# Centred rows in the attention stage and row factors in the logits of the slot stage of a vision tower

## Chip, cores and metric

One core of a Trainium2 chip runs the whole program. The metric is the device time of one execution in microseconds (us). TensorE (PE in the profile) does the matrix products and transposes, VectorE (DVE) and ScalarE (ACT) the element work, GpSimd (POOL) small copies, and SyncE (SP) issues nearly all DMA transfers.

## What is computed

64 images of 224 x 224 are cut into 196 patches each, embedded to D = 192 features, and passed through one layer of sigmoid attention with 12 heads and one soft mixture of 64 experts ("slots"), with a layer norm after each. All arithmetic is fp32.

```python
h = patches @ Wp.T + bp                                 # 64 x 196 x 192
h = layernorm(h + attention(h))                         # eps 1e-5
xn = h * rsqrt(mean(h * h) + 1e-5) * norm_w             # rms norm
tok = xn / max(|xn|, 1e-5)
sl = slots / max(|slots|, 1e-5) * scale                 # 64 slots
logits = einsum('sd,btd->bst', sl, tok)
dispatch, combine = softmax(logits, over t), softmax(logits, over s)
y = einsum('btd,bst->bsd', xn, dispatch)
y = fc2(gelu(fc1(y)))                                   # own weights for each slot
h = layernorm(h + einsum('bsd,bst->btd', y, combine))
```

The slot stage works on the rows after the first layer norm. Per token, layer norm, rms norm and the unit length together are one subtraction of the mean and one factor.

## The kernel before

The work is in pairs of images (32 pairs), rows of 98 tokens on partitions, four tiles of 98 x 192 per pair. The order on every engine is written out by hand, with semaphores between the engines; there is no scheduler. There are four stages.

**Attention** (pairs 0 to 31). TensorE computes embedding, q, k, v, scores, attention and output projection; ScalarE the sigmoids. VectorE works for pair n while TensorE is in pair n + 1: `residual` adds the bias and fills `rt` (the residual rows, two buffers), `row_moments` takes mean and variance, `weighted_rows` forms (row - mean) * norm_w into `ut` (L1172), `row_squares` sums its squares. Only then come `v_out` (L1129) and `q_out` (L1137, L1142) of the pair ahead, and TensorE's `qk` (L483) waits for `v_out`: its second of three products for the first half, the third for the second half. SP stores `rt` to `r_dram` (L338) as soon as `residual` has been done, and behind that issues the load of a later pair's pixels (L319), which the products of L466 read.

**Factors.** The moments of all rows are kept in tables. `roots` (ScalarE, L908 to L910) and `factors` (VectorE, from L1221) turn them into a scale `gs` and an offset `gb = -mean * gs` for each row: once for pairs 0 to 28 within the last attention pair, once for the last three pairs within step 5 and 6 of the slot stage.

**Slot stage.** A software pipeline with one step per pair. Step n has, on each engine and in this order (the number in brackets is how many pairs behind the step the work is):

- TensorE: `weights_transposed` (3; L704, L710), `logits` (1; L685), `y_transposed` (4; L728, L729), `h_transposed` (0; L672, eight transposes), `slot_inputs` (3; L720), `logit_rows` (1; L694).
- ScalarE: `exp_slots` (2; L955), `comb_out` (3; L966), `yT_out` (4; L979, L982), `hT2_out` (0; L949, twice), `exp_tokens` (1; L962), `y_out` (3; L975), `normalise` (-1; L940, twice).
- VectorE: `dispatch_rows` (3; L1293), `token_sum` (2; L1285), `logits_out` (1; L1254, L1258), `over_slots` (2; L1274 to L1278), `normalise` (-1; L1239, twice), `slot_max` (1; L1263, L1267).

`normalise` reads the raw rows `rin`, loaded from `r_dram` by SP (L359) into four buffers, and writes `h1s`, again four buffers: image 0 of the pair on ScalarE, image 1 on VectorE. `h_transposed` and `slot_inputs` read `h1s`. The logits come out of PSUM in `logits_out`, one instruction that multiplies by a tile of ones and takes the maximum over tokens. SP also loads the weights of the first four slot pairs in this stage. Steps 8 to 27 are a hardware loop of four steps per turn, the others are written out.

**Experts and end.** 32 slot pairs, each with 2 x 1152 KB of weights from DRAM, then the combination with the residual rows read again from `r_dram`, the last layer norm, and the output.

Of the kernel before, what the change touches and what calls it, by code (L numbers as in the profile page):

```python
# [27 lines left out]
NS, F = 64, 768  # L28
# [33 lines left out]
def at(n):  # L62
    return At(n, n // 2, n % 2)
# [14 lines left out]
TABLE_OPS = 5  # L78
# [64 lines left out]
def vit_tower(nc, x, wp, bp, attn_bias, wqk, wqk_lo, bqk, masks, wv, wv_lo, bv, wo, wo_lo, bo, slots, scale, w1, b1, w2, b2,  # L143
              norm_w, norm_c, norm_y, ident_d, out):

    r_dram = nc.dram_tensor("residual_rows", (IMG2, TP, 4 * D), F32, kind="Internal").ap()
    y2_dram = nc.dram_tensor("slot_outputs", (NPAIR, 2, NB, D), F32, kind="Internal").ap()

    with ExitStack() as ctx:
# [62 lines left out]
        rin = [p2.take(TP, 4, D) for _ in range(RING)]  # L212
        h1s = [p2.take(TP, 2, TT, D) for _ in range(RING)]
        hT2 = [p2.take(KP, 2, KT, NTOK) for _ in range(2)]
        ones = p2.take(128, NTOK)
# [56 lines left out]
        r_in = [sem(f"r_in{u}") for u in range(RING)]  # L272
        rq_in = [sem(f"rq_in{u}") for u in range(RING)]
        ones_set, dg_ready = sem("ones_set"), sem("dg_ready")
        gs_ready = sem("gs_ready")
        h1_ready = [sem("h1_ready0"), sem("h1_ready1")]
# [37 lines left out]
        def _(sp):  # L314
# [21 lines left out]
            def store_r(p):  # L336
                sp.wait_ge(r_ready, 2 * p.n + 2)
# [15 lines left out]
            def load_r(p):  # L353

                if later(p, RING):
                    for s in h1_ready:
                        sp.wait_ge(s, p.n - RING + 1)
                sp.wait_ge(r_out[p.par], 16 * (p.n // 2 + 1))
                sp.dma_start(rin[p.ring].rearrange("p n d -> p (n d)"),  # L359
                             r_dram[bass.ds(p.n, 1)].rearrange("a p n -> (a p) n")).then_inc(r_in[p.ring], 16)  # L360
# [26 lines left out]
            for n in range(IMG2 - 4, IMG2 - 1):  # L387
                store_r(at(n))
            for u in range(RING):
                load_r(ringed(0, u))  # L390
            store_r(at(IMG2 - 1))
            for n in range(RING, NPAIR):
                load_r(ringed(0, n))
                if n == 6:
                    sp.wait_ge(kept, 2 * IMG2)
                k = n // 3 - 2
                if n % 3 == 0 and 0 <= k < 2 * RING:
                    (load_w1, load_w2)[k % 2](ringed(0, k // 2))
# [46 lines left out]
        def _(pe):  # L445
# [157 lines left out]
            def slots_transposed():  # L603
# [3 lines left out]
                last.then_inc(slT_done, 1)  # L607

# [52 lines left out]
            def h_transposed(p):  # L661
                if not later(p, 1):
                    pe.wait_ge(sig_done, 12 * IMG2)
                for s in h1_ready:
                    pe.wait_ge(s, p.n + 1)
# [793 lines left out]
```

## Time and profile before

| | |
|---|---|
| runs of the kernel before | 1244.92, 1261.57 and 1305.94 us, median 1261.57 |
| the profiled execution | 1245.24 us, of which the span from first to last instruction is 1243.4 |
| mean granted clock of TensorE | 0.985 |
| busy share | PE 95%, PEld 65%, ACT 55%, DVE 39%, POOL 8% |
| DMA | 161.56 MB, mean 130 GB/s |
| attention | from the start to 826 us |
| slot stage | 826 to 967 us |
| experts | 967 to about 1143 us |

Busy shares are averages over stages with different limits; what bounds a stage is read from that stage alone. A row in brackets says how long the engine had been idle before and what released it.

### The profile page before, as it was taken

The numbers are of one execution on the slowest core, as the hardware profiler recorded it, in microseconds if no ns is written. First come the engines' busy times: TensorE is split into PE (matmuls) and PEld (weight loads), VectorE is DVE, ScalarE is ACT, GpSimd is POOL, SyncE is SP. The second block draws the span as 40 slices with busy tenths as digits, with TensorE's granted clock in tenths as the row PEclk, the third lists the DMA queues.
The fourth block names the chain that finished last, engine by engine and source line by source line (L and its number), as shares of the span: only waits on it lengthen the run. The fifth ranks groups of instructions, "written<-read, shape, count | busy, mean of one in ns | idle before, by whom it ended". The sixth has DMA issues, their size and how long they took to land.

```text
span 1243.4 us, 32330 instructions
## 1 busy us (share of the span) xinstructions
PE 1183.4 (95%) x12430; PEld 804.3 (65%) x12430; DVE 487.7 (39%) x1685; ACT 687.5 (55%) x1232; POOL 97.1 (8%) x236
## 2 busy tenths in 40 slices
PE   7899999999999999999999999998999998989996
PEld 4576667666766676667666766675666455556764
DVE  1124322432243224322432243357888122222665
ACT  1455545554555455545554555668999422223576
POOL 1000000000000000000000000000000111110663
PEclk7899999999999999999999999998999999999998
DMA  6112111211121112111211120024451799997696
GB/s 187 39 51 83 63 48 48 83 63 48 48 86 59 48 48 84 61 48 48 87 58 48 48 87 21 11 89 173 155 190 31 277 422 421 422 422 305 209 273 202
DMA packets 50598, 161.56 MB, mean 130 GB/s; under 512 B 6038, under 2 KB 28480, under 8 KB 38400
## 3 DMA queue, kind: packets, MB, share of 16 engines
q1 hardware_dynamic: 37568, 151.41, 33.4%
q10 hardware_dynamic: 12992, 9.64, 2.5%
q8 instruction: 25, 0.41, 0.1%
q14 instruction: 13, 0.11, 0.0%
HBM read 138.61 MB, written 22.41 MB: 130 GB/s over the span
## 4 chain that ended last, share of the span: by engine, by line
PE 73%; ACT 11%; DMA 9%; issue 3%; ACTq 2%; SPq 1%; DVE 1%; POOL 0%; DVEq 0%; POOLq 0%
PE psum L539 13%; PE psum L466 10%; DMA slot_outputs<-arena 8%; PE psum L555 7%; PE psum L483 6%; PE psum L476 5%; ACT arena L1037 4%; PE psum L487 4%; PE psum L520 4%; PE psum L595 3%; PE psum L570 3%; PE psum L783 2%; PE psum L599 2%; PE psum L525 2%; PE psum L757 2%
## 5 line engine op out<-in xcount | busy, mean ns | idle before, releaser
L856 ACT ACTIVATE arena<-psum,arena 98x784 f32<-98x784 f32 x384 | 329.9, 912 | 275.1 <-PE psum L539 275.1
L539 PE MATMUL psum<-arena 32*98 32x196 f32 x3072 | 177.5, 344 | 6.4 <-ACT arena L856 6.4
L1153 DVE TENSOR_TENSOR arena<-psum,arena 98x384 f32<-98x384 f32 x64 | 32.7, 552 | 371.7 <-PE psum L599 371.7
L539 PEld LDWEIGHTS psum<-arena 32*98 32x98 f32 x3072 | 114.8, 159 | 66.4 <-issue 56.7
L466 PE MATMUL psum<-arena 128*128 128x392 f32 x384 | 137.0, 505 | 0.8 <-DVE arena L1137 0.8
L466 PEld LDWEIGHTS psum<-arena 128*128 128x128 f32 x384 | 70.9, 191 | 56.7 <-issue 10.6
L555 PE MATMUL psum<-arena 98*32 98x196 f32 x2048 | 98.4, 331 | 0.0
L1137 DVE TENSOR_SCALAR arena<-psum,arena 64x392 f32<-64x392 f32 x64 | 43.4, 678 | 103.4 <-PE psum L487 102.9
L783 PE MATMUL psum<-arena 128*64 128x192 f32 x768 | 69.4, 328 | 12.5 <-issue 9.6
L483 PE MATMUL psum<-arena 128*128 128x392 f32 x192 | 73.5, 518 | 6.7 <-DVE arena L1129 6.7
L555 PEld LDWEIGHTS psum<-arena 98*32 98x32 f32 x2048 | 60.0, 109 | 30.5 <-issue 16.2
L783 PEld LDWEIGHTS psum<-arena 128*64 128x64 f32 x768 | 57.3, 136 | 32.2 <-issue 28.7
L476 PE MATMUL psum<-arena 128*64 128x196 f32 x768 | 72.5, 338 | 0.7 <-ACT arena L863 0.7
L872 ACT ACTIVATE arena<-psum,arena 64x392 f32<-64x392 f32 x64 | 37.4, 584 | 64.7 <-PE psum L487 64.3
L1072 POOL COPY arena<-arena 98x8 f32 x32 | 10.1, 316 | 743.2 <-DVE arena L1165 743.2
L1011 ACT ACTIVATE arena<-arena 128x768 f32<-128x768 f32 x32 | 27.0, 845 | 69.8 <-DVE arena L1339 69.8
L476 PEld LDWEIGHTS psum<-arena 128*64 128x64 f32 x768 | 52.4, 138 | 18.2 <-issue 8.2
L1348 DVE COPY arena<-psum 128x192 f32<-128x192 f32 x32 | 11.5, 358 | 122.3 <-DMA slot_outputs<-arena 108.0
L1129 DVE TENSOR_TENSOR arena<-psum,arena 98x384 f32<-98x384 f32 x64 | 32.7, 553 | 60.3 <-PE psum L525 36.3
L483 PEld LDWEIGHTS psum<-arena 128*128 128x128 f32 x192 | 34.2, 191 | 33.6 <-issue 8.8
L1005 ACT ACTIVATE arena<-psum 128x768 f32<-128x768 f32 x32 | 26.0, 812 | 54.0 <-PE psum L764 53.9
L1037 ACT ACTIVATE arena<-psum,arena 98x192 f32<-98x192 f32 x128 | 54.4, 504 | 0.6 <-ACT arena L1037 0.5
(126 smaller groups left out, 1803.4 us busy)
## 6 DMA issues: line engine op xcount, KB each, us to landing
arena<-in_w SPq DMA_DIRECT2D x64, 1152.0 KB, 11.5
arena<-in_x SPq DMA_DIRECT2D x31, 1176.0 KB, 5.2
arena<-residual_rows SPq DMA_DIRECT2D x64, 294.0 KB
residual_rows<-arena SPq DMA_DIRECT2D x32, 294.0 KB
out<-arena ACTq DMA_DIRECT2D x32, 294.0 KB
slot_outputs<-arena SPq DMA_DIRECT2D x32, 96.0 KB, 11.1
arena<-slot_outputs SPq DMA_DIRECT2D x64, 48.0 KB, 3.9
arena<-in_x SPq DMA_DIRECT2D x2, 588.0 KB, 4.7
```

The lines of the kernel that those rows point to most:

```text
L466: last = mm(ps_g[1][:, 0:TWO], wp_s[:, k, 0:MAIN], xs[p.par][:, k].rearrange("p i n -> p (i n)"), start=k == 0, stop=k == PK - 1)
L476: last = mm(ps_g[1][64 * i:64 * i + 64, 0:NTOK], wp_s[:, k, MAIN:D], xs[p.par][:, k, i, :], start=k == 0, stop=k == PK - 1)
L483: return mm(ps_g[g][:, 0:TWO], wqk_s[:, 128 * m:128 * m + 128], hM[p.par], start=True, stop=False)
L487: return mm(ps_g[g][:, i * NTOK:(i + 1) * NTOK], wqk_l[rows, 128 * m:128 * m + 128], hL[p.par][rows, :], start=False, stop=stop)
L520: mm(rows_of(g)[:, t, :], hM[p.par][:, cols(i, t)], wv_s, start=t == 0, stop=False)
L539: last = mm(ps_sc[0:TP, c, t * NTOK:(t + 1) * NTOK], k_s[rows, cols(i, t)], qm[p.par][g][rows, i * NTOK:(i + 1) * NTOK], start=True, stop= ...
L555: last = mm(ps_g[3][32 * c:32 * c + 32, i * NTOK:(i + 1) * NTOK], v_pair(p, i, c, a, t), sigM[i][:, c, a, t, :], start=a == 0 and t == 0, ...
L783: last = mm(bank(6)[64 * s:64 * s + 64, 0:D], hidT[j.par][:, k, 64 * s:64 * s + 64], w2_s[j.ring][:, s, k, :], start=k == 0, stop=k == FK - 1)
L856: fn(dst.rearrange("p a t n -> p a (t n)"), ps_sc[0:TP, strips, 0:TWO], ACT.Sigmoid, bias=abias, scale=float(D) ** -0.5).then_inc(sig_done, 1)
L872: last = fn(ks[p.par][1][64 * c:64 * c + 64], ps_g[1][64:128, 0:TWO], ACT.Identity, bias=bqk_c[64:128, 2:3])
L1037: last = fn(ob[i.ring][:, t, :], summed(i, t), ACT.Identity, bias=nm4[i.ring][:, t:t + 1], scale=rs4[i.ring][:, t:t + 1])
L1137: last = v.tensor_scalar(qm[p.par][2][64 * e:64 * e + 64], ps_g[1][0:64, 0:TWO], bqk_c[0:64, 2:3], mask_c[0:64, e:e + 1], ALU.add, ALU.mult)
```

## The change

`weighted_rows` becomes two instructions on all four tiles: the mean is subtracted in `rt` itself, then the product with norm_w goes to `ut`. SP stores `rt` only after the subtraction (`c_ready`), so `r_dram` holds centred rows. The slot stage no longer has `normalise`: `h_transposed` and `slot_inputs` read the loaded rows `rin` (now eight buffers, no `h1s`), and the one factor per token is applied in `logits_out`, whose tile of ones is replaced by a tile of factors along tokens. These tiles lie in `comb`, where the combine weights of the same pair are written later. To get there, the table `gs` is transposed on TensorE (pairs 0 to 28), copied by VectorE, written to DRAM by SP and read back, broadcast over 64 partitions; for the last three pairs the table is written to DRAM element by element. `dispatch_rows` takes `gb = 1 / rms` as its factor. The hardware loop of the slot stage is gone: all steps are written out.

```diff
+ROWS = 8
+FIRST = 4
-TABLE_OPS = 5
+TABLE_OPS = 4
 def route(engine, step, first=-1):
-    for n in range(first, 2 * RING):
+    for n in range(first, NPAIR + 4):
         step(Step(n // RING, n % RING))
-    with engine.Fori(2, NPAIR // RING - 1) as i:
-        for u in range(RING):
-            step(Step(i, u))
-    for u in range(RING + 4):
-        step(Step(NPAIR // RING - 1, u))
...
             def store_r(p):
-                sp.wait_ge(r_ready, 2 * p.n + 2)
+                sp.wait_ge(c_ready, p.n + 1)
...
+            def load_r(n):
+                if n >= ROWS:
+                    sp.wait_ge(y_done, n - ROWS + 1)
+                sp.wait_ge(r_out[n % 2], 16 * (n // 2 + 1))
+                sp.dma_start(rin[n % ROWS].rearrange("p n d -> p (n d)"), r_dram[n]).then_inc(r_in[n % ROWS], 16)
+
+            def load_factors(part, first, last):
+                rows = g_dram[4 * first:4 * last, :].rearrange("(n u t) p -> u n (t p)", u=2, t=TT)
+                for u in range(2):
+                    sp.dma_start(comb[NS * u:NS * u + NS, first:last, :],
+                                 rows[u].unsqueeze(0).to_broadcast([NS, last - first, NTOK])).then_inc(g_in[part], 16)
...
+            sp.wait_ge(gsT_ready, 1)
+            sp.dma_start(g_dram[0:4 * EARLY, :], gsT[0:4 * EARLY, :]).then_inc(g_out, 16)
+            sp.wait_ge(g_out, 16)
+            sp.wait_ge(tokL_done, IMG2)
+            load_factors(0, 0, FIRST)
+            load_factors(1, FIRST, EARLY)
...
+                if n == 2 * ROWS:
+                    sp.wait_ge(gs_ready, 2)
+                    sp.dma_start(g_dram[4 * EARLY:, :].rearrange("c p -> p c"), gs[:, 4 * EARLY:], allow_slow_non_contiguous=True).then_inc(g_out, 16)
+                    sp.wait_ge(g_out, 32)
+                    load_factors(2, EARLY, IMG2)
...
+                pe.wait_ge(gs_ready, 1)
+                tr(ps_g[1][0:4 * EARLY, 2 * NS:2 * NS + TP], gs[:, 0:4 * EARLY], ident[0:TP, 0:TP]).then_inc(gsT_done, 1)
...
             def h_transposed(p):
-                for s in h1_ready:
-                    pe.wait_ge(s, p.n + 1)
+                pe.wait_ge(r_in[p.n % ROWS], 16 * (p.n // ROWS + 1))
...
             def weighted_rows(p):
-                for n in range(4):
-                    last = v.scalar_tensor_tensor(out=ut[:, n, :], in0=rt[p.par][:, n, :],
-                                                  scalar=mvt[p.par][:, n, 0:1], in1=nw_b,
-                                                  op0=ALU.subtract, op1=ALU.mult)
-                last.then_inc(u_ready, 1)
+                v.tensor_tensor(rt[p.par], rt[p.par], mvt[p.par][:, :, 0:1].to_broadcast([TP, 4, D]), ALU.subtract
+                                ).then_inc(c_ready, 1)
+                dve.wait_ge(c_ready, p.n + 1)
+                v.tensor_tensor(ut, rt[p.par], nw_b.unsqueeze(1).to_broadcast([TP, 4, D]), ALU.mult
+                                ).then_inc(u_ready, 1)
...
-                v.tensor_tensor_reduce(out=zs[p.par], in0=bank(2)[:, 0:NTOK], in1=ones, scale=1.0,
+                v.tensor_tensor_reduce(out=zs[p.par], in0=bank(2)[:, 0:NTOK], in1=comb[:, p.n, :], scale=1.0,
```

ScalarE, one step of the slot stage after the tables of the last pairs (step 6); L940 is `normalise`. Before:

```order
L955 ACTIVATE arena<-arena 98x256
L966 ACTIVATE arena<-psum 128x196
L979 ACTIVATE arena<-psum,arena 128x128
L982 ACTIVATE arena<-psum,arena 64x128 x2
L949 ACTIVATE arena<-psum 96x392 x2
L962 ACTIVATE arena<-arena 128x196
L975 ACTIVATE arena<-psum,arena 128x192
L940 ACTIVATE arena<-arena 98x192 x2
```

The same step after the change (L960 is `exp_slots`, L954 `hT2_out`, L981 `y_out`):

```order
L960 ACTIVATE arena<-arena 98x256
L972 ACTIVATE arena<-psum 128x196
L985 ACTIVATE arena<-psum,arena 128x128
L988 ACTIVATE arena<-psum,arena 64x128 x2
L954 ACTIVATE arena<-psum 96x392 x2
L967 ACTIVATE arena<-arena 128x196
L981 ACTIVATE arena<-psum,arena 128x192
```

The two instructions at the end of the step are gone; nothing else has moved.

VectorE, an attention pair from the moments to the squares. Before (L1172 is `weighted_rows`):

```order
L1160 BN_STATS arena<-arena 98x6 x4
L1165 BN_AGGR arena<-arena 98x2 x4
L1172 SCALAR_TENSOR_TENSOR arena<-arena 98x192 x4
L1181 ISA arena<-arena 98x192
```

And after the change (L1175 and L1178 are `weighted_rows`):

```order
L1164 BN_STATS arena<-arena 98x6 x4
L1169 BN_AGGR arena<-arena 98x2 x4
L1175 TENSOR_TENSOR arena<-arena 98x768
L1178 TENSOR_TENSOR arena<-arena 98x768
L1185 ISA arena<-arena 98x192
```

Four instructions of 192 elements have become two of 768 at the same place.

SP, from the last stores of the attention stage on. Before:

```order
L338 DMA residual_rows<-arena 98x768 x3
L359 DMA arena<-residual_rows 98x768 x4
L338 DMA residual_rows<-arena 98x768
L359 DMA arena<-residual_rows 98x768 x3
L366 DMA arena<-in_w1 128x2304
```

And after the change, where L396 writes the transposed factors and L362 reads them back, broadcast:

```order
L337 DMA residual_rows<-arena 98x768 x2
L357 DMA arena<-residual_rows 98x768 x8
L337 DMA residual_rows<-arena 98x768
L396 DMA row_factors<-arena 116x98
L362 DMA arena<-row_factors 64x4x196 x2
L362 DMA arena<-row_factors 64x25x196 x2
L337 DMA residual_rows<-arena 98x768
L357 DMA arena<-residual_rows 98x768 x2
L369 DMA arena<-in_w1 128x2304
```

Eight loads of rows now stand ahead of the store of pair 30, and the five transfers of factors ahead of the store of pair 31.

## Rows read from the trace of the kernel before

**Rows 1.** The page's first line: the span.

```profile
span 1243.4 us, 32330 instructions
```

**Rows 2.** Busy us (x instructions) by stretch: PE, PEld, DVE, ACT, POOL; PEclk, DMA, GB/s.

```profile
856.00:862.00 6.00, 6.00 (x34) 3.99 (x33) 3.96 (x18) 4.05 (x13) 0.00 (x0) 0.52 0.31 105
```
```profile
880.00:910.00 30.00, 27.55 (x246) 18.58 (x244) 24.59 (x93) 29.70 (x92) 0.00 (x0) 1.00 0.52 179
...
1000.00:1100.00 100.00, 91.58 (x812) 55.22 (x810) 21.34 (x34) 28.98 (x35) 13.38 (x36) 1.00 1.02 422
```

**Rows 3.** Timeline of ScalarE, one step of the slot stage (start, length, what).

```profile
888.52 0.41 ACT L955 ACTIVATE arena<-arena 98x256 f32<-98x256 f32 x1
...
889.04 0.36 ACT L979 ACTIVATE arena<-psum,arena 128x128 f32 x1
...
890.06 0.88 ACT L949 ACTIVATE arena<-psum 96x392 f32<-96x392 f32 x2
...
891.57 0.98 ACT L940 ACTIVATE arena<-arena 98x192 f32<-98x192 f32 x2
892.45 0.41 ACT L955 ACTIVATE arena<-arena 98x256 f32<-98x256 f32 x1
```

**Rows 4.** Timeline of TensorE: a turn without a wait, and a steady step.

```profile
848.08 0.27 PE L729 MATMUL psum<-arena 128*64 128x128 f32 x1
848.19 0.84 PE L672 MATMUL psum<-arena 98*96 98x98 f32 x8
```
```profile
888.68 0.88 PE L672 MATMUL psum<-arena 98*96 98x98 f32 x8 [0.31 <-ACT arena L940]
...
891.03 0.89 PE L685 MATMUL psum<-arena 96*64 96x196 f32 x8
...
892.02 0.27 PE L729 MATMUL psum<-arena 128*64 128x128 f32 x1
```

**Rows 5.** Timeline of VectorE in the same step.

```profile
890.71 0.67 DVE L1239 TENSOR_SCALAR arena<-arena 98x192 f32<-98x192 f32 x2 [0.61 <-PE psum L720]
```

**Rows 6.** Timelines of an attention pair: VectorE, then TensorE, then SP.

```profile
518.52 1.41 DVE L1172 SCALAR_TENSOR_TENSOR arena<-arena 98x192 f32<-98x192 f32 x4
...
521.75 1.02 DVE L1129 TENSOR_TENSOR arena<-psum,arena 98x384 f32<-98x384 f32 x2 [0.59 <-PE psum L525]
```
```profile
522.49 2.24 PE L483 MATMUL psum<-arena 128*128 128x392 f32 x6
```
```profile
528.49 4.23 PE L466 MATMUL psum<-arena 128*128 128x392 f32 x12
```
```profile
518.74 0.34 SPq L319 DMA_DIRECT2D arena<-in_x  x1
```

**Rows 7.** Timeline of VectorE: a two-input instruction of 768 elements, in the experts' stage.

```profile
974.61 0.96 DVE L1339 TENSOR_TENSOR arena<-psum,arena 128x768 f32<-128x768 f32 x1 [11.41 <-PE psum L773]
```

**Rows 8.** Timeline of TensorE: the transposes of steps 0, 6, 7 and 31.

```profile
826.05 0.88 PE L672 MATMUL psum<-arena 98*96 98x98 f32 x8
```
```profile
855.03 1.54 PE L672 MATMUL psum<-arena 98*96 98x98 f32 x8 [0.36 <-ACT arena L940]
...
861.31 1.04 PE L672 MATMUL psum<-arena 98*96 98x98 f32 x8
```
```profile
955.42 0.88 PE L672 MATMUL psum<-arena 98*96 98x98 f32 x8 [0.31 <-ACT arena L940]
```

**Rows 9.** Timelines at the seam: the slots' transposes, the first logits out of PSUM.

```profile
818.84 0.32 PE L606 MATMUL psum<-arena 64*96 64x64 f32 x2
```
```profile
832.08 0.36 DVE L1254 CUSTOM_DVE_ANT_0 arena<-psum,arena 128x196 f32<-128x196 f32 x1 [0.31 <-PE psum L685]
```

**Rows 10.** DMA: a queue of short packets (packets, MB, busy share), issues with their landing.

```profile
q10 hardware_dynamic: 12992, 9.64, 2.5%
```
```profile
arena<-in_x SPq DMA_DIRECT2D x31, 1176.0 KB, 5.2
...
arena<-in_bp SPq DMA_DIRECT2D x1, 1.0 KB, 5.4
```

More of the change, by code:

```diff
@@ L211, in vit_tower @@
         p2 = Layout(arena, work_at)
-        rin = [p2.take(TP, 4, D) for _ in range(RING)]
-        h1s = [p2.take(TP, 2, TT, D) for _ in range(RING)]
+        rin = [p2.take(TP, 4, D) for _ in range(ROWS)]
+        gsT = p2.take(128, TP)
         hT2 = [p2.take(KP, 2, KT, NTOK) for _ in range(2)]
-        ones = p2.take(128, NTOK)
         zs = [p2.take(128, NTOK) for _ in range(2)]
@@ L929, in _ @@
             step(at(IMG2 - 1), next_too=False)
-            def normalise(p):
-                if isinstance(p.n, int) and p.n in (0, EARLY):
-                    act.wait_ge(gs_ready, 1 + p.n // EARLY)
-                act.wait_ge(r_in[p.ring], 16 * (p.turn + 1))
-                if later(p, 4):
-                    act.wait_ge(y_done, p.n - 3)
-                for t in range(TT):
-                    row = bass.ds(4 * p.n + t, 1)
-                    last = fn(h1s[p.ring][:, 0, t, :], rin[p.ring][:, t, :], ACT.Identity, bias=gb[:, row],
-                              scale=gs[:, row])
-                last.then_inc(h1_ready[0], 1)
             def hT2_out(p):
@@ L1221, in factors @@
                 v.reciprocal(rstd[:, c], tmp[:, c])
-                table(v.reciprocal(gs[:, c], rms[:, c]), n + 1)
-                table(v.tensor_tensor(nrm[:, c], ssu[:, c], gs[:, c], ALU.mult), n + 2)
+                table(v.reciprocal(gb[:, c], rms[:, c]), n + 1)
+                table(v.tensor_tensor(nrm[:, c], ssu[:, c], gb[:, c], ALU.mult), n + 2)
                 table(v.tensor_scalar(nrm[:, c], nrm[:, c], EPS, None, ALU.max), n + 3)
                 table(v.reciprocal(tmp[:, c], nrm[:, c]), n + 4)
-                table(v.tensor_tensor(gs[:, c], gs[:, c], tmp[:, c], ALU.mult), n + 5)
-                v.scalar_tensor_tensor(out=gb[:, c], in0=mv[:, c, 0], scalar=-1.0, in1=gs[:, c], op0=ALU.mult,
-                                       op1=ALU.mult).then_inc(gs_ready, 1)
+                v.tensor_tensor(gs[:, c], gb[:, c], tmp[:, c], ALU.mult).then_inc(gs_ready, 1)
                 dve.wait_ge(gs_ready, build + 1)
-            def normalise(p):
-                dve.wait_ge(r_in[p.ring], 16 * (p.turn + 1))
-                if later(p, 4):
-                    dve.wait_ge(y_done, p.n - 3)
-                for t in range(TT):
-                    row = bass.ds(4 * p.n + TT + t, 1)
-                    last = v.tensor_scalar(h1s[p.ring][:, 1, t, :], rin[p.ring][:, TT + t, :],
-                                           gs[:, row], gb[:, row], ALU.mult, ALU.add)
-                last.then_inc(h1_ready[1], 1)
             def logits_waits(p):
                 dve.wait_ge(lg_done, p.n + 1)
-                if not later(p, 1):
-                    dve.wait_ge(ones_set, 1)
+                if p.n in (0, FIRST, EARLY):
+                    dve.wait_ge(g_in[(0, FIRST, EARLY).index(p.n)], 32)
                 if later(p, 2):
@@ L1299, in dve_step @@
                                    (2, over_slots),
-                                   (-1, normalise), (1, slot_max)):
+                                   (1, slot_max)):
                     if s.has(lag):
```

50 lines of the change are left out of this document (25 added, 25 removed).

## The prediction

> **What bounds the kernel now.** I first read the busy times by stretch [rows 2]. In the steady part of the slot stage ScalarE is busy for 29.70 of 30 us, VectorE for 24.59. With the experts the DMA share is 1.02 at 422 GB/s, so that stage moves as a whole with the moment at which the slot stage ends. In attention the timelines show TensorE's products without a bracket, and VectorE waiting for it ahead of `v_out` [rows 6]: only TensorE's own work counts there. The change touches the attention stage (VectorE and SP), the seam, and the slot stage.
>
> Then the timelines of one steady step. ScalarE starts `exp_slots` at 888.52 and again at 892.45, a period of 3.93 us without a gap; `normalise` holds it from 891.57 to 892.45, 0.88 us [rows 3]. TensorE waits 0.31 us ahead of its transposes, and the releaser is that very `normalise` (L940) [rows 4]. VectorE waits 0.61 us for TensorE in each step, ahead of its own `normalise`, whose two instructions take 0.67 us [rows 5]. So ScalarE bounds the steady steps, with TensorE close behind it.
>
> **What is removed from a steady step.** ScalarE: 3.93 - 0.88 = 3.05 us remain. VectorE: 3.93 - 0.61 - 0.67 = 2.65 us. TensorE: nothing is removed but the wait. Its step runs from 888.68 to the start of L729 at 892.02, 3.34 us, and where nothing is waited for the next transposes start 0.11 us after L729 (848.08 and 848.19): 3.45 us [rows 4]. TensorE becomes the bound. The period lies between 3.45 (no wait left) and 3.93 (another wait takes the place of this one). I take 3.50: close to the lower end, since ScalarE has 0.4 us to spare, but not on it, because one loop of hand-overs is nearly as long. It goes through `logits` and `y_transposed` (from the start of L685 at 891.03 to the end of L729 at 892.29, 1.26 us) [rows 4], then ScalarE's `yT_out` (L979 at 889.04 to L949 at 890.06, 1.02) and `hT2_out` (0.88) [rows 3], and back to the next `logits`: 3.16 us, so some 0.3 us of slack for its hand-overs.
>
> Steps 7 to 31 are 24 periods, from 861.31 to 955.42, 94.1 us [rows 8]. At 3.50 they are 84.0 us. **Term 1: -10.1 us** (between -11.3 and 0).
>
> **The first steps.** Steps 0 to 7 take 35.3 us (826.05 to 861.31) [rows 8]. Here VectorE also does the last pair's residual work and ScalarE loads tables and takes the roots of the last pairs. VectorE, on which the first steps wait, loses three times its `normalise` (0.6 us of each step's time) and gains 0.5 (next part): 1.3 us. From step 4 on ScalarE leads into the roots and loses two more `normalise` on its path (1.8 us), of which TensorE's own 3.45 us per step leaves about 0.9. Then comes a dip: in 856 to 862 the granted clock was 0.52 [rows 2], which is the 1.2 GHz level, after TensorE had waited for the roots; step 6 took 6.28 us (855.03 to 861.31). The roots and their two table loads stay, so I let the dip stay. **Term 2: -2.2 us.** Bounds: 0 if the roots swallow it, -5 if the dip goes as well (6.28 - 3.50 = 2.8 more).
>
> **Attention: two instructions of 768 elements for four of 192.** The four take 1.41 us [rows 6]. No such instruction in SBUF is in the trace; the nearest row is L1339, 128 x 768 with one broadcast operand, 0.96 us [rows 7]. Two of them: 1.92 us, so VectorE comes to `v_out` 0.5 us later. There it waits 0.59 us for TensorE [rows 6]: hidden. If that cover were gone, `qk` is next: its three products start at 522.49 and take 2.24 us, so the second, which needs the first half of `v_out`, starts at 523.24, while that half is done about 0.55 us after 521.75, at 522.30. Another 0.93 us of cover, 1.5 us in all. Bounds of the extra time: 0 and 2.6 us (two instructions at 2 us each). I take 0.5, cost 0.
>
> The store of `rt` now comes after the moments and the subtraction. It stood ahead of the pixel load, issued at 518.74 [rows 6]; the subtraction would end near 518.52 + 0.96 = 519.5, so with the store's own issue that load goes out about 1.1 us later, and behind 294 KB more. It lands in 5.2 us [rows 10] and is needed at 528.49 [rows 6]: 4.5 us of cover now, over 2.5 after. Cost 0; without the cover TensorE would wait by what the load is late, in each of some 28 pairs.
>
> **The seam.** TensorE gets one more transpose (98 x 116) behind those at 818.84, whose two take 0.32 us [rows 9]: **term 3: +0.2 us**, on the path, since TensorE has no gap there. The table it reads is finished about 9 us earlier, so its new wait costs nothing, and what is queued behind it (the scores of the last pair) isn't held up. Then VectorE copies (about 820.1) and SP writes to DRAM, waits, and reads back the first four pairs. They are needed at 832.08 [rows 9]. The slowest small transfer that I have is 5.4 us from issue to landing [rows 10]: 820.1 + 5.4 + 5.4 + 0.7 for issues = 831.6. It just holds, even so; a miss would cost a few us, once. The next 25 pairs come as 3200 packets of 784 bytes. The queue of 742-byte packets spent 2.5% of 16 x 1243.4 us on 12992 packets, 38 ns each [rows 1, 10], so 7.6 us over 16 engines, needed some 15 us later. What is queued behind them on SP is the store of pair 31, itself not ready before about 839.
>
> In step 11 SP writes the last three pairs' factors in 1176 packets of 4 bytes and waits for them. At 38 ns that is 2.8 us, with 5.4 us for a landing 8.2 us. Behind it wait the loads of rows of pair 17 and later, each issued about five steps (17 us) ahead of its use: hidden. The DMA page of the Trainium skill ("DMA: Bandwidth & Descriptors", Specifications) says that transfers under 512 bytes fall to a read-modify-write below line rate. No row here has 4-byte packets; by that rule the write is longer than my 2.8 us, and beyond about 15 us it would stall the steps.
>
> **The loop written out.** Outside the loop, in steps 28 to 31, TensorE waits 0.31 us for L940 exactly as in it [rows 8, 4], and ScalarE has no gap at the turns of the loop: removing the loop gives 0. The Trainium skill ("Runtime: NRT & Kernel Launch", Instruction fetch mechanics) holds that a taken branch breaks sequential fetch and can stall an engine, which would make the written-out form a gain of its own; the trace shows no such stall on ScalarE, so the sum has none.
>
> **Sum.** -10.1 - 2.2 + 0.2 = -12.1 us. Against the profiled execution of 1245.2 us (span 1243.4 [rows 1] and 1.8 us around it): **1233 us**, 1.0% less. The three runs of before have a median of 1261.57, 1.3% above the fastest, so a median of the changed kernel can lie as far above my sum without any cause in it. A measurement of this kernel tells about 2% from no change; 12 us is half of that.
>
> **The rivals.**
>
> *Forecast, 1233 us (chance 0.62).* TensorE bounds the slot steps at 3.45 to 3.6 us.
>
> *The hand-overs bind (0.16), 1238 us.* The loop through `yT_out`, `hT2_out` and `logits` has only 0.3 us of slack; if its four hand-overs between the engines cost 0.13 us each beyond the durations, the period is 3.70: 24 x 0.23 = 5.4 us, with terms 2 and 3 -7.4. For it: TensorE's order within the step is fixed. Against: ScalarE then has idle time of its own to absorb it.
>
> *The dip goes (0.08), 1229 us.* With the transposes released earlier TensorE idles less ahead of step 6 and keeps 2.4 GHz: 2.8 us more and up to 1 us of the early steps. Against: the roots are still waited for.
>
> *The subtraction is dear (0.06), slower.* The two 768-element instructions in `weighted_rows` take 2.0 us each instead of 0.96, for instance because one operand is a broadcast mean with a step and the result is written in place. The extra is 4.0 - 1.41 = 2.6 us, 1.5 of it covered, so TensorE waits 1.1 us in each of 31 pairs: +33 us, 1266 us. It decides from 1.66 us per instruction on (3.32 - 1.41 - 1.52 = 0.39 us, times 31 = 12.1). Against: 0.96 us in rows 7, which has a broadcast operand as well.
>
> *The factors come late (0.04), 1235 to 1245 us.* The first round trip through DRAM takes over 12 us, or the 4-byte write over 15.
>
> *It does not do what it says (0.04), 1243 to 1247 us.* The removed wait of TensorE on L940 is replaced by one on the rows' load, because SP is now held up by other waits, and the period stays near 3.9.
>
> **How the numbers follow.** Likeliest: 1233. The range runs from 1226 (periods at 3.45 and the dip gone: -11.3 - 5 and a little) to 1250 (the hand-overs bind and the run-to-run spread of before on top). Faster by over 2% has no mechanism of its own, only the spread of the runs: 0.09. Slower by over 2%: the dear subtraction and a share for spread, 0.07. Within 2%: 0.84.
>
> **What the profile after would show.** Steps at 3.45 to 3.55 us between TensorE's transposes, with no wait ahead of them; ScalarE at about 3.05 of each 3.5 us; VectorE's two new instructions near 0.96 us each and the wait ahead of `v_out` down from 0.59 to about 0.1; attention unchanged; the first logits released by TensorE, not by a DMA; experts 12 us earlier. I am wrong if `logits` or the transposes wait for ScalarE's L949 work, if `v_out` is waited for in attention, if a DMA releases `logits_out`, or if the granted clock is low for longer in the slot stage.

## The result and the profile after

| | before | after |
|---|---|---|
| median of the runs (us) | 1250.82 (1243.52 to 1306.28, 22 runs) | 1242.27 (1229.3 to 1268.32, 22 runs) |
| ratio | | 0.9943, 95% interval 0.9918 to 0.9969 |
| profiled execution, its span | 1245.24, 1243.4 | 1242.17, 1240.4 |
| mean granted clock | 0.985 | 0.977 |

The ratios leave out runs that took over 1.5% more than the fastest of their kernel. The change gains 0.57%, about 7 us (0.0057 x 1250.8). The forecast was 12.1 us. The interval leaves out 1, so there is a gain, and it is little over half of what was worked out. Between the two profiled executions the difference is only 3.0 us; the rest of the 7 us lies in runs of before that took up to 1261.6 us, and no trace shows where.

The page of the kernel after: the span, and TensorE's granted clock in 40 slices of 31 us.

```profile
span 1240.4 us, 31761 instructions
...
PEclk8899999999999999999999999996799999999998
```

Slices 28 and 29, in the first half of the slot stage, stand at 6 and 7. Before, the clock was low there for some 7 us only (855 to 862; [rows 2] show six of them). The same by stretch (columns as in rows 2), with a steady part of the slot stage and pieces of attention and of the experts:

```profile
849.00:882.00 33.00, 32.97 (x169) 22.25 (x170) 14.71 (x58) 18.07 (x55) 0.00 (x0) 0.50 0.37 128
890.00:940.00 50.00, 49.43 (x464) 36.12 (x462) 38.59 (x144) 46.99 (x145) 0.00 (x0) 1.00 0.70 193
380.00:730.00 350.00, 350.00 (x4091) 239.11 (x4093) 130.58 (x364) 190.82 (x267) 14.69 (x28) 1.00 0.17 60
1000.00:1100.00 100.00, 90.76 (x808) 55.00 (x804) 21.29 (x34) 28.91 (x35) 12.70 (x34) 1.00 1.02 421
```

From 849 to 882 the granted clock is 0.50, the 1.2 GHz level, while TensorE is busy for 32.97 of 33.00 us. The whole low stretch runs from 848.5 to 882.6, 34 us. Now the timeline of TensorE around it (L728 is the second half of `weights_transposed`, L703 `logits`, L690 the transposes that open a step, as L672 did in rows 4 and 8):

```profile
846.20 0.38 PE L722 MATMUL psum<-arena 128*98 128x128 f32 x2
848.15 0.39 PE L728 MATMUL psum<-arena 98*128 98x98 f32 x2 [1.57 <-DVE arena L1268]
849.03 1.57 PE L703 MATMUL psum<-arena 96*64 96x196 f32 x8 [0.49 <-ACT arena L954]
...
851.02 1.51 PE L690 MATMUL psum<-arena 98*96 98x98 f32 x8
...
857.28 1.51 PE L690 MATMUL psum<-arena 98*96 98x98 f32 x8
...
882.32 0.98 PE L690 MATMUL psum<-arena 98*96 98x98 f32 x8
...
889.27 0.84 PE L690 MATMUL psum<-arena 98*96 98x98 f32 x8
...
892.67 0.84 PE L690 MATMUL psum<-arena 98*96 98x98 f32 x8
```

TensorE waits 1.57 us for VectorE's `over_slots` (L1268) and 0.49 us for ScalarE; the clock falls at 848.5, between the two. VectorE in turn had waited 2.18 us for ScalarE, which stood at the roots and their two table loads:

```profile
843.34 1.28 ACT L926 ACT_TABLE_LOAD   x1
...
845.26 1.28 ACT L960 ACT_TABLE_LOAD   x1
846.55 0.42 ACT L960 ACTIVATE arena<-arena 98x256 f32<-98x256 f32 x1
```
```profile
847.01 0.42 DVE L1264 TENSOR_REDUCE arena<-arena 98x4 f32<-98x256 f32 x1 [2.18 <-ACT arena L960]
```

From the fall on the same eight products take 1.57 instead of 0.88 us and a step 6.26 us (851.02 to 857.28; five such steps to 882.32). At 2.4 GHz a step takes 3.41 us (889.27 to 892.67, with the rounding of the starts) where it took 3.93 before.

The steady step on ScalarE, `exp_slots` to `exp_slots`, with no `normalise` in it (compare [rows 3]):

```profile
892.22 0.42 ACT L960 ACTIVATE arena<-arena 98x256 f32<-98x256 f32 x1
...
895.63 0.42 ACT L960 ACTIVATE arena<-arena 98x256 f32<-98x256 f32 x1
```

Where the two spans part: step 0 starts 2.8 us earlier (826.05 [rows 8], 823.27 below), the slot stage up to the experts' first product is 1.3 us shorter, the rest 1.1 us longer, in all 3.0. The 2.8 us lie mostly in stretches at 1.2 GHz in the first 46 us, which were shorter in this execution (19 to 26 and 36 to 43 us, before 18 to 32 and 39 to 46). At least 1.9 of them are not the change's: e3_before_unrolled below, with the attention code of before, starts step 0 at 824.18.

### The profile page after: what moved, and what is told of

Same layout as the page of the kernel before. It is cut to its first block, busy times and chain, and to the rows that moved or that the text cites. A ratio compares the mean times of both kernels' runs of the same rounds, so it can differ in the third digit from the quotient of the medians.

```text
span 1240.4 us, 31761 instructions
## 1 busy us (share of the span) xinstructions
PE 1188.6 (96%) x12431; PEld 811.9 (65%) x12431; DVE 487.5 (39%) x1556; ACT 667.0 (54%) x1168; POOL 113.7 (9%) x235
## 4 chain that ended last, share of the span: by engine, by line
PE 77%; DMA 10%; ACT 6%; issue 2%; DVE 1%; SPq 1%; ACTq 1%; POOL 0%; DVEq 0%; POOLq 0%
PE psum L556 13%; PE psum L483 10%; DMA slot_outputs<-arena 8%; PE psum L572 7%; PE psum L500 6%; PE psum L493 5%; ACT arena L1042 4%; PE psum L504 4%; PE psum L537 4%; PE psum L612 3%; PE psum L587 3%; PE psum L801 2%; PE psum L616 2%; PE psum L542 2%; PE psum L703 2%
## 5 line engine op out<-in xcount | busy, mean ns | idle before, releaser
L1157 DVE TENSOR_TENSOR arena<-psum,arena 98x384 f32<-98x384 f32 x64 | 32.7, 553 | 372.3 <-PE psum L616 372.3
L1076 POOL COPY arena<-arena 98x8 f32 x32 | 26.8, 838 | 723.8 <-DVE arena L1169 723.8
L836 PE MATMUL psum<-arena 98*98 98x192 f32 x256 | 49.2, 334 | 6.6 <-ACT arena L1042 5.0
```

Source lines behind the costliest of these rows:

```text
L836: mm(bank(2 * i.ring + e)[0:TP, t * D:(t + 1) * D], dg[i.ring][:, n, :], rq[i.ring][:, n, :], start=t == 0, stop=False)
```

## The experiments

One table for all, read from the starts of the transposes (steps 0, 7 and 31) and the first product of the experts, all in us. The low stretch is the longest one at 1.2 GHz in the slot stage, to the nearest us. The row of e9_extra_early is that of its longest run.

| kernel | steps 0-7 | steps 7-31 | slot stage | low stretch | ratio to before |
|---|---|---|---|---|---|
| before | 35.26 | 94.11 | 141.59 | 855-862 | 1 |
| after | 34.01 | 94.08 | 140.29 | 848-883 | 0.9943 |
| e1_fill | 30.23 | 82.43 | 124.84 | none | 0.9807 |
| e2_before_fill | 32.90 | 94.48 | 139.60 | none | 0.9965 |
| e3_before_unrolled | 35.26 | 94.07 | 141.55 | 853-860 | 0.9952 |
| e4_act_extra | 35.92 | 93.68 | 142.78 | 852-859 | 0.9999 |
| e5_roots_later | 31.62 | 96.20 | 140.00 | 854-888 | 0.9929 |
| e6_half_fill | 30.23 | 82.43 | 124.82 | none | 0.9847 |
| e7_shift | 36.13 | 87.65 | 135.96 | 852-873 | 0.9916 |
| e8_attention_part | 36.61 | 94.72 | 143.55 | 848-861 | 1.0028 |
| e9_extra_early | 35.28 | 110.5 | 157.96 | 852-923 | 0.9915 |
| e10_extra_late | 34.00 | 103.01 | 150.20 | 849-883 | 0.9997 |
| e11_attention_fill | 38.46 | 94.66 | 145.35 | 848-859 | 0.9997 |
| e12_start_fill | 30.25 | 82.42 | 124.84 | none | 0.9786 |

**e1_fill**: the kernel after, with idle products in the waits. `keep_busy` exists already: products of the identity into a PSUM bank that is rewritten before it is read, so their results go nowhere.

```diff
+            def fill(p, at, count, g=2):
+                if isinstance(p.n, int) and p.n == at:
+                    keep_busy(g, count)
...
+                fill(p, 5, 2)
...
+                fill(p, 3, 6)
...
+                fill(p, 0, 3, 7)
```

The three places are ahead of `logits` of pair 5, between the halves of `weights_transposed` of pair 3, and ahead of `slot_inputs` of pair 0.

> The changed kernel, with eleven idle products (128 x 128, fp32, results unused) on TensorE in the three places where it waits around the roots of the last pairs: 3 ahead of slot_inputs of pair 0, 6 ahead of the second half of weights_transposed of pair 3, 2 ahead of logits of pair 5. Theory A (the waits around the roots let the granted clock fall to 1.2 GHz, and the 33 us in which it stays there, 849 to 882, swallow the gain): without the waits there is no low stretch there, steps 6 to 11 take 3.41 us instead of 6.26, and the time is 1242 - 15 = about 1227 us. Rival B (the low clock comes from the denser work of the steady steps themselves, not from the waits): the low stretch stays and the time is about 1242 us.

Measured 1227.56 us (1226.45 to 1228.82, 4 runs), ratio 0.9807 (0.9724 to 0.989). The stretch, and then the timeline of TensorE in the filled wait (L467 idle products, L734 and L708 the products that were L728 and L703):

```profile
849.00:882.00 33.00, 32.61 (x303) 23.69 (x303) 26.03 (x100) 30.82 (x97) 0.00 (x0) 1.00 0.54 179
```
```profile
847.12 1.50 PE L467 MATMUL psum<-arena 128*128 128x128 f32 x12
848.84 0.39 PE L734 MATMUL psum<-arena 98*128 98x98 f32 x2 [0.21 <-DVE arena L1275]
849.06 0.64 PE L467 MATMUL psum<-arena 128*128 128x128 f32 x4
849.71 0.88 PE L708 MATMUL psum<-arena 96*64 96x196 f32 x8
```

In the same 33 us 303 products run where there were 169, VectorE does 26.03 us of work instead of 14.71 and ScalarE 30.82 instead of 18.07. The slot stage is 15.45 us shorter (140.29 - 124.84). The low stretch held back the gain, and without the idle time there is no stretch.

**e2_before_fill**: idle products at the same places of the kernel before, to see whether filling alone makes the gain.

```diff
+                fill(p, 5, 2)
...
+                fill(p, 3, 8)
...
+                fill(p, 0, 2, 7)
```

> The kernel before with twelve such idle products (2, 8 and 2) in the same three places. Theory A: its low stretch of 6.5 us (855 to 861.5) goes too, and since ScalarE bounds its steps the time falls by about 2 us, to 1243. Rival B: the low stretch stays, time unchanged within 1 us.

Measured 1242.92 us (1239.85 to 1243.78, 10 runs), ratio 0.9965 (0.9935 to 0.9996). The low stretch is gone here too, and it was worth 2.0 us of the slot stage (141.59 - 139.60); the steady steps stay at 3.93. So the filling by itself is 0.35 of the 1.9% of e1_fill: with a full clock on both sides the change takes 14.8 us off the slot stage (139.60 - 124.84).

**e3_before_unrolled**: the kernel before with the loop of the slot stage written out.

```diff
-    for n in range(first, 2 * RING):
+    for n in range(first, NPAIR + 4):
         step(Step(n // RING, n % RING))
-    with engine.Fori(2, NPAIR // RING - 1) as i:
...
```

> The kernel before with the loop of the slot stage written out and nothing else changed. If the written-out form were what lengthens the low stretch (other fetches, other moments), the low stretch is about 30 us and the time 3 to 10 us longer than before. Theory A with the written-out form as a bystander: time and low stretch as before (6.5 us, within 1 us).

Measured 1245.82 us (1242.32 to 1306.51, 10 runs), ratio 0.9952 (0.9911 to 0.9993). The interval stops just short of 1, but every row of the slot stage is as before, 35.26 and 94.07 us against 35.26 and 94.11. The 2.9 us by which its span (1240.5) is shorter lie ahead of step 0, which starts at 824.18, and behind the slot stage. The written-out form neither gains in the slot stage nor brings the long stretch.

**e4_act_extra**: the kernel after with ScalarE's load put back, two instructions of `normalise`'s shape in each step, whose result nobody reads.

```diff
+            def extra(p):
+                for t in range(TT):
+                    fn(spare[p.par][:, t, :], rin[p.n % ROWS][:, t, :], ACT.Identity, bias=gb[:, t:t + 1], scale=gs[:, t:t + 1])
...
-                                   (3, y_out)):
+                                   (3, y_out), (0, extra)):
```

> The changed kernel with two activations of 98 x 192 added to each slot step on ScalarE, at the place and of the size of the removed normalise, into a spare tile (results unused). If my reading of the steady steps is right, the period outside a low stretch is back at 3.9 us, so 26 steps x 0.5 = 10 to 13 us are lost where the clock is high. Whether the low stretch is 6 or 33 us says what its length goes with: 6 us (time about 1243) if it goes with ScalarE's share of the step, 33 us (time about 1250 to 1255) if not.

Measured 1247.32 us (1243.83 to 1256.86, 10 runs), ratio 0.9999 (0.9958 to 1.004). ScalarE, one step, `exp_slots` to `exp_slots`, with the extra instructions at L995:

```profile
901.34 0.99 ACT L995 ACTIVATE arena<-arena 98x192 f32<-98x192 f32 x2
902.22 0.41 ACT L961 ACTIVATE arena<-arena 98x256 f32<-98x256 f32 x1
...
905.28 0.98 ACT L995 ACTIVATE arena<-arena 98x192 f32<-98x192 f32 x2
906.15 0.41 ACT L961 ACTIVATE arena<-arena 98x256 f32<-98x256 f32 x1
```

The period is 3.93 us again and the gain is gone: those 0.88 us of ScalarE are what term 1 is made of, while VectorE's two instructions of `normalise` stay out. The low stretch is 7 us long in this trace, with the same roots and the same factors through DRAM. So nothing that the change adds makes a long stretch by necessity. The trace has one more, of 3.4 us (838.2 to 841.6), behind a wait of 1.09 us for VectorE that ends at 838.05.

**e5_roots_later**: the kernel after with `ROOTS_AT` 6 in place of 5, the roots of the last pairs one step later.

```diff
-ROOTS_AT = 5
+ROOTS_AT = 6
```

> The changed kernel with the roots of the last pairs on ScalarE one slot step later (after step 5 instead of step 4). TensorE still waits for them, about 3.4 us later in its program. Theory P (how long the clock stays low depends on when the wait falls): the low stretch has another length than 33 us, and the time moves with it, between 1227 and 1245 us. Theory L (it depends on the load of the steps, TensorE without a gap): the low stretch stays at 30 us or more and the time within 2 us of 1242.

Measured 1240.72 us (1230.36 to 1246.36, 10 runs), ratio 0.9929 (0.9888 to 0.997). The stretch moves with the wait: `weights_transposed` now waits 2.04 us up to 853.68, and the clock is low from 854 to 888. Steps 0 to 7 are shorter by 2.4 us and the later ones longer by 2.1. This is one of the longer of its runs; they go from 1230 to 1246 us with mean clocks from 0.988 down to 0.973.

**e6_half_fill**: of the idle products of e1_fill only those inside `weights_transposed` of pair 3, and three in place of six.

```diff
-                fill(p, 3, 6)
+                fill(p, 3, 3)
```

> The changed kernel with only three idle products on TensorE, inside its wait of 1.57 us ahead of the second half of weights_transposed of pair 3; the waits of 0.97 us in step 3 and 0.49 us ahead of logits of pair 5 stay. If any wait of about 1 us is enough, the clock still falls and the time is about 1242 us; if it takes the sum of the waits around the roots, it does not and the time is about 1228 us.

Measured 1227.88 us (1227.57 to 1230.7, 4 runs), ratio 0.9847 (0.9801 to 0.9893). TensorE:

```profile
847.48 0.83 PE L467 MATMUL psum<-arena 128*128 128x128 f32 x6
849.19 0.39 PE L734 MATMUL psum<-arena 98*128 98x98 f32 x2 [0.88 <-DVE arena L1275]
850.06 0.88 PE L708 MATMUL psum<-arena 96*64 96x196 f32 x8 [0.48 <-ACT arena L961]
```

Waits of 0.88 and 0.48 us are left, and the clock doesn't fall. 0.83 us of products that compute nothing (each of the three is two passes in the trace) take 15.5 us off the slot stage (140.29 - 124.82).

**e7_shift**: the kernel after with 15 idle products in place of 4 ahead of step 1 of the slot stage, so that the same wait comes at another moment.

```diff
-RAMP = {1: 4, 2: 6, 3: 4}
+RAMP = {1: 15, 2: 6, 3: 4}
```

> The changed kernel with eleven more idle products in step 1 (15 instead of 4), about 3 us of TensorE work in one place 17 us ahead of the wait, which shifts the roots and all that follows by up to 3 us. Theory P: another length of the low stretch, the time is 1242 + 3 only by accident. Theory L: low stretch as before the shift, time 1243 to 1245 us.

Measured 1236.96 us (1233.11 to 1246.75, 10 runs), ratio 0.9916 (0.9886 to 0.9946). The stretch is 20 us:

```profile
852.00:872.00 20.00, 20.00 (x106) 13.33 (x102) 9.21 (x38) 11.02 (x35) 0.00 (x0) 0.50 0.37 127
```

The waits are 1.56 and 0.48 us, those of the kernel after (1.57 and 0.49), and come 2.7 us later. Equal waits, 20 us against 34: their length doesn't set that of the stretch.

**e8_attention_part**: the kernel before with the attention half of the change alone: two instructions in `weighted_rows`, the store of `rt` behind `c_ready`, and the offset `gb` made zero, since the rows are centred already.

```diff
-                sp.wait_ge(r_ready, 2 * p.n + 2)
+                sp.wait_ge(c_ready, p.n + 1)
...
+                v.tensor_tensor(rt[p.par], rt[p.par], mvt[p.par][:, :, 0:1].to_broadcast([TP, 4, D]), ALU.subtract
+                                ).then_inc(c_ready, 1)
+                dve.wait_ge(c_ready, p.n + 1)
+                v.tensor_tensor(ut, rt[p.par], nw_b.unsqueeze(1).to_broadcast([TP, 4, D]), ALU.mult
+                                ).then_inc(u_ready, 1)
...
-                v.scalar_tensor_tensor(out=gb[:, c], in0=mv[:, c, 0], scalar=-1.0, in1=gs[:, c], op0=ALU.mult,
+                v.scalar_tensor_tensor(out=gb[:, c], in0=mv[:, c, 0], scalar=0.0, in1=gs[:, c], op0=ALU.mult,
```

> The kernel before with only the attention part of the change: the mean is subtracted in the residual rows by one instruction of 768 elements, the product with norm_w by a second, and the store waits for the first. The slot stage keeps normalise, with an offset of zero since the rows come centred. Expected by my prediction: VectorE 0.5 us later at v_out, covered, time as before within 1 us (1245). The rival (the two instructions are dear) has 33 us more; the trace of the changed kernel with 0.96 us each already speaks against it.

Measured 1251.3 us (1247.64 to 1257.58, 10 runs), ratio 1.0028 (0.9999 to 1.0056). No new wait stands in attention. It comes in step 4 of the slot stage (the timelines of SP, ScalarE and TensorE, L941 being `normalise`, L673 the transposes):

```profile
841.89 0.33 SPq L339 DMA_DIRECT2D residual_rows<-arena  x1
842.35 1.24 SPq L360 DMA_DIRECT2D arena<-residual_rows  x3
```
```profile
846.73 0.99 ACT L941 ACTIVATE arena<-arena 98x192 f32<-98x192 f32 x2 [1.99 <-DMA arena<-residual_rows]
```
```profile
847.77 1.54 PE L673 MATMUL psum<-arena 98*96 98x98 f32 x8 [1.29 <-ACT arena L941]
```

SP's store of the last pair now waits for the subtraction, and behind it in the queue stand the loads of rows; with only four buffers they come too late for `normalise`. The full change has eight buffers and eight loads ahead of that store, and no such wait. By these rows the later store together with only four buffers costs the time. That eight buffers would take the cost from this half alone is argued; no run has it.

**e9_extra_early and e10_extra_late**: the extra instructions of e4_act_extra only up to step 4, or only from step 5 on, to see which of them kept the stretch short in e4_act_extra: those before the wait or those during the stretch.

```diff
             def extra(p):
+                if p.n < 5:
```
```diff
             def extra(p):
+                if p.n >= 5:
```

> The changed kernel with the two added activations of e4 only in the slot steps 0 to 4, before the roots. In e4 the low stretch was 7 us, in the changed kernel 33, and TensorE had no gap within either. If what came before the fall decides the length (Theory P in its form of history or moment), the low stretch is again about 7 us here, and since the later steps keep their 3.41 us the time is about 1242 - 12 + 2 = 1232 us. If the load of the steps after it decides (Theory L), it is about 33 us and the time 1243.

> The changed kernel with the two added activations only from slot step 5 on, after the roots. Theory P: the low stretch is as in the changed kernel, about 33 us, and the steps after it take 3.9 us: about 1250 us. Theory L: low stretch about 7 us, time about 1244 us.

e10_extra_late: 1249.82 us (1241.36 to 1253.66, 4 runs), ratio 0.9997 (0.994 to 1.0053). The stretch:

```profile
849.00:882.00 33.00, 32.66 (x168) 22.08 (x168) 14.98 (x58) 23.56 (x68) 0.00 (x0) 0.50 0.38 130
```

As long as in the kernel after, with ScalarE's load in it back (23.56 us against 18.07). So that load doesn't keep the stretch short. After it the period is 3.93.

e9_extra_early: runs of 1264.49, 1233.49, 1247.68 and 1234.02 us, ratio 0.9915 (0.9839 to 0.999). The ratio is that of the other three; the profile is that of the first, the longest:

```profile
850.00:922.00 72.00, 70.29 (x362) 47.89 (x362) 32.74 (x122) 40.18 (x122) 0.00 (x0) 0.51 0.44 141
```

The clock is low for 72 us (851.7 to 923.4), behind a wait of 2.42 us. The other three runs, 17 to 31 us shorter, went with a mean clock of 0.984, 0.973 and 0.980 instead of 0.959. So one program has low stretches of different lengths in different runs, and one trace of e9_extra_early can't say what the early load does; two of its runs did come out near the 1232 us expected for a short stretch. In the kernel after the spread is smaller: 17 of 22 runs have a mean clock of 0.974 to 0.978, as the profiled one has (0.977), three have 0.983 to 0.987 (1229.3 to 1235.5 us), and the longest, 1268.3 us, has 0.954. The long stretch is its usual course.

**e11_attention_fill**: e8_attention_part with the idle products of e2_before_fill, meant to take the clock out and leave the attention half's own cost.

```diff
+                fill(p, 5, 2)
...
+                fill(p, 3, 8)
...
+                fill(p, 0, 2, 7)
```

> The attention part alone (as e8) with the twelve idle products of e2 around the roots. e8 was 3.5 us slower than before, but its trace shows no new wait in attention and a low stretch of 14 us (846 to 860) where before has 6.5. If the clock is all of it, this kernel is as fast as e2 (1243 us, within 1.5). If the attention part costs something of its own, it is about 3 us slower than e2.

Measured 1248.58 us (1248.17 to 1249.51, 4 runs), ratio 0.9997 (0.9955 to 1.0039). The clock was still low from 848 to 859: in step 4 TensorE waits 1.23 us for `normalise`, itself behind the late rows as in e8_attention_part, and 1.18 us for VectorE, and no idle product stands there. It doesn't tell the attention half's own cost; the bound from both runs is that it is under 0.6%.

**e12_start_fill**: e6_half_fill with products of a zero tile in the waits of the first pair, 20 behind the first product of its `qk` and 7 ahead of each of two groups of its scores.

```diff
+            def start(p, count):
+                if isinstance(p.n, int) and p.n == 0:
+                    for _ in range(count):
+                        mm(ps_g[3][:, 0:128], zeros, zeros, start=True, stop=True)
...
+                start(p, 20)
...
+                if i == 0 and g:
+                    start(p, 7)
```

> The kernel of e6 (three idle products inside the wait for the roots) with 34 more idle products at the start of the program, where TensorE waits too: 20 ahead of the second product of qk of pair 0 (a wait of 5.5 us for VectorE), and 7 ahead of each of the second and third group of scores of pair 0 (2.0 us each for ScalarE). The trace of e6 has the granted clock at 1.2 GHz in 20 to 27 and in 37 to 45 us. Theory A, applied to these places: both stretches go, TensorE's work in them takes half as long, and the time falls by 3 to 7 us against e6 (1227.9), to 1221 to 1225. If these stretches come from something else (the first transfers, the start itself), they stay and the time is 1227 to 1230 us.

Measured 1222.41 us (1222.09 to 1241.92, 4 runs), ratio 0.9786 (0.9593 to 0.9979), mean clock 0.996. The same stretches of e6_half_fill and of e12_start_fill:

```profile
20.00:30.00 10.00, 6.86 (x20) 4.27 (x21) 3.70 (x7) 1.75 (x3) 0.00 (x0) 0.66 0.28 111
36.00:44.00 8.00, 6.08 (x56) 4.14 (x51) 0.00 (x0) 3.91 (x5) 0.00 (x0) 0.61 0.00 0
```
```profile
20.00:30.00 10.00, 7.89 (x37) 4.56 (x37) 3.92 (x8) 1.75 (x3) 0.00 (x0) 1.00 0.22 93
36.00:44.00 8.00, 8.00 (x92) 5.73 (x85) 1.02 (x2) 5.07 (x8) 0.00 (x0) 1.00 0.43 153
```

Both start stretches are gone, and step 0 begins at 818.55 instead of 824.32. The median is 5.5 us under that of e6_half_fill, and the lowest of all kernels here. One of the four runs took 1241.92 us at a mean clock of 0.979, so the clock can still fall with the products in place.

## Why the prediction was wrong, step by step

**The step that failed is the dip, in term 2**: "The roots and their two table loads stay, so I let the dip stay." It stayed, but not at its size. The prediction carried over the one step of 6.28 us of the trace of before as if the length of the dip belonged to the kernel. In the changed kernel five whole steps took 6.26 us. Against e6_half_fill the low stretch of 34 us costs 15.5 us of the slot stage, where it cost 2.0 before (e2_before_fill). So of the 14.8 us that the change is worth there at a full clock, the longer stretch takes 13.5 (15.5 - 2.0), and 1.3 are left. The rival "the dip goes" had the right object and too small a price, 4 us (1233 - 1229), since it was priced from the short dip too. The prediction did name the clock being low for longer as something that would make it wrong, but gave it no chance and no price; the median, 1242.27, lies inside the range only through its margin for hand-overs and spread.

**Term 1 (-10.1) was right in mechanism, and small by 1.6 us.** ScalarE bounded the steps: e4_act_extra gives the old period back. TensorE is the bound now: 49.43 of 50.00 us busy, ScalarE 46.99, at 3.41 us a step, so the rival "the hand-overs bind" (3.70) is out. The forecast took 3.50 and held 3.45 for the least possible. That bound was 0.04 us too high: it was read in a step whose transposes stand behind a wait and take 0.88 us, where without one they take 0.84 [rows 4]. ScalarE is left with 3.20 us of work in a step (46.99 / 50 x 3.41), not 3.05, and still has time to spare. At a full clock steps 7 to 31 take 82.43 us, -11.7, just outside the bound of -11.3. In the kernel after they take 94.08, as long as before.

**Term 2 (-2.2), apart from the dip,** has no fault that the rows show: steps 0 to 7 went from 35.26 to 34.01 (-1.25) with 8.8 us of them at the low clock (848.5 to 857.28), and to 30.23 (-5.0) with the clock kept up, which is the bound given for "the dip goes as well".

**Term 3 (+0.2)** is the one new transpose of TensorE at the seam. It has no bracket, and moves the next group by 0.13 us; the start of step 0 stands below it.

```profile
816.25 0.30 PE L626 MATMUL psum<-arena 98*116 98x98 f32 x1
816.38 1.98 PE L467 MATMUL psum<-arena 128*128 128x128 f32 x16
...
823.27 0.88 PE L690 MATMUL psum<-arena 98*96 98x98 f32 x8
```

**Attention** cost nothing, as forecast. VectorE (compare [rows 6]):

```profile
515.66 0.96 DVE L1175 TENSOR_TENSOR arena<-arena 98x768 f32<-98x768 f32 x1
516.66 0.96 DVE L1178 TENSOR_TENSOR arena<-arena 98x768 f32<-98x768 f32 x1
...
519.04 1.02 DVE L1133 TENSOR_TENSOR arena<-psum,arena 98x384 f32<-98x384 f32 x2 [0.19 <-PE psum L542]
```

0.96 us each, as taken from rows 7, and the wait ahead of `v_out` fell from 0.59 to 0.19 us; TensorE is busy for 350.00 of 350.00 us. The pixel load is issued behind the later store and lands later, 7.5 us after its issue instead of 5.2 [rows 10]:

```profile
arena<-in_x SPq DMA_DIRECT2D x31, 1176.0 KB, 7.5
```
```profile
517.41 0.35 SPq L318 DMA_DIRECT2D arena<-in_x  x1
```

No product waits for it, but the cover is thinner than the forecast had it: the products that read the pixels start at 525.64, so 525.64 - 517.41 - 7.5 leaves 0.7 us, where over 2.5 was worked out. The rival "the subtraction is dear" is refuted by these rows.

**The factors** were in time. SP's write, its reads, and VectorE's first logits:

```profile
817.35 0.25 SPq L396 DMA_DIRECT2D row_factors<-arena  x1
819.27 4.00 SPq L362 DMA_DIRECT2D arena<-row_factors  x4
```
```profile
829.29 0.36 DVE L1244 CUSTOM_DVE_ANT_0 arena<-psum,arena 128x196 f32<-128x196 f32 x1 [0.88 <-PE psum L703]
```

TensorE releases the first logits, no DMA does. SP goes on 1.9 us after the issue of the write (817.35 to 819.27), where 5.4 was taken for its landing. The 4-byte write is issued at 884.51 and SP goes on at 893.84, 9.3 us later, against an estimate of 8.2. Of the loads of rows one is late, by 0.6 us, at 920.66:

```profile
PE psum L690 <- DMA arena<-residual_rows: 0.6, 1, 0.6
```

The prediction had that at nothing ("hidden"). Whether the write is its cause isn't shown: e1_fill makes the same write and has no such wait. The write took 1.1 us more than the estimate, far from the 15 us beyond which it was to stall the steps.

**Unrolling** is worth 0 as forecast (e3_before_unrolled), and the experts moved as a whole, to within 1.1 us.

**What stays open** is what decides the length of a low stretch once the clock has fallen: in these traces 7 us (before, e3, e4), 10 (e11), 14 (e8), 20 (e7), 34 (after, e5, e10) and 72 (e9). One trace each, of kernels whose runs differ, can rule out only what would set the length by itself. The written-out form doesn't (e3_before_unrolled), nor does the load of the later steps (e10_extra_late), nor the length of the waits: e7_shift waited as long as the kernel after, and the kernel before waited longer, 2.13 and 0.48 us, and had the short stretch. The kernel after itself waits 2.07 us ahead of the experts' first product (963.56), and the clock is low behind that for 3.4 us only (964.5 to 968). Roots one step later move the stretch and left its length in the trace as it was (e5_roots_later). Since one program has stretches of different lengths, the moment at which the fall comes is a likely part of it; that was argued, not shown.

## What to carry to other kernels

A change that makes TensorE the bound should be priced with its clock: list the longest waits of TensorE ahead of the part that is to become TensorE-bound (here the clock fell behind 1.57 us, in e4_act_extra behind 1.09, and not behind 0.88 in e6_half_fill), and give a longer stretch at 1.2 GHz a rival and a price of its own, the time of the steps at both levels from the rows (here 6.26 against 3.41 us a step). A dip's length in the trace of one kernel need not carry over to the changed kernel, nor to the next run of the same one. Where a wait next to table loads can't be removed, a few idle products in it are the cheap test, and here they were also the cure in every run of e1_fill and e6_half_fill (mean clocks 0.987 to 0.990).

## What the runs showed of the hardware

**A busy TensorE at 1.2 GHz.** The Trainium skill ("TensorE: Matmul & The Clock Gate", What's actually happening) says that the gate's default is throttled and that activity releases it. The fall after idle time agrees with the traces, and so does the cure by idle products. The release doesn't follow in the same way: busy for 32.97 of 33.00 us, and in e7_shift for 20.00 of 20.00, TensorE stayed at 1.2 GHz. The measurement decides; being busy was not enough to bring the clock back at once.

**GpSimd beside VectorE's new instructions.** The small copy of the moments on POOL, from the page before and the page after (count, busy us, mean ns):

```profile
L1072 POOL COPY arena<-arena 98x8 f32 x32 | 10.1, 316 | 743.2 <-DVE arena L1165 743.2
```
```profile
L1076 POOL COPY arena<-arena 98x8 f32 x32 | 26.8, 838 | 723.8 <-DVE arena L1169 723.8
```

It starts at 515.82, beside the subtraction of 515.66, and takes 0.86 us in that pair; in the pair of before shown in [rows 6] it took 0.32. VectorE's four former instructions had two inputs in SBUF as well, but each took 0.35 us (1.41 for four [rows 6]), the new one 0.96. The Trainium skill ("SBUF — State Buffer", Who interferes with whom) says that a VectorE instruction with two SBUF inputs contends with a GpSimd instruction that reads SBUF, and that the order of issue decides which of them blocks. The trace agrees: the copy, which came second, ends at 516.68, the subtraction at 516.62. Nothing waits for the copy, so it costs nothing here.
